# Layer-0 edge sums added on VectorE, gather row numbers held in SBUF, and receiver terms handed over by groups of four nodes

**Profiler page.** One profiled execution on the slowest core, in us unless ns is written; L12 is line 12 of the kernel. 1 busy time (PEld: TensorE's weight loads), 2 busy tenths in 40 slices (PEclk: granted clock), 3 DMA queues, 4 the chain that ended last, 5 costly groups with the idle time before them and its releaser, 6 DMA issues. The chain is left out here.

```text
span 8601.7 us, 62295 instructions
## 1 busy us (share of the span) xinstructions
PE 2602.2 (30%) x11329; PEld 1776.3 (21%) x11329; DVE 5379.9 (63%) x9193; ACT 2169.4 (25%) x5055; POOL 5284.8 (61%) x5323
## 2 busy tenths in 40 slices
PE   4677777677777767000000000005100000000000
PEld 4444444444444546000000000004100000000000
DVE  7677777677777757455565565564456555655657
ACT  3566666666666643000000000001000000000001
POOL 4566656565666563666666666647766666666654
PEclk8888888888888889555555555557555555555555
DMA  7455555555555558565565555653555565655656
GB/s 234 141 158 154 156 153 152 149 158 152 155 156 158 153 144 184 158 188 185 177 193 182 183 186 181 187 172 95 143 178 182 183 185 179 190 183 180 190 177 210
DMA packets 821679, 1467.60 MB, mean 171 GB/s; under 512 B 215770, under 2 KB 552287, under 8 KB 821085
## 3 DMA queue, kind: packets, MB, share of 16 engines
q0 software_dynamic: 250192, 671.13, 29.4%
q1 hardware_dynamic: 571404, 795.57, 27.3%
HBM read 754.20 MB, written 713.36 MB: 171 GB/s over the span
## 5 line engine op out<-in xcount | busy, mean ns | idle before, releaser
L1782 POOL DMA_INDIRECT gb_g<-table,ix_g x3126 | 2973.6, 951 | 1565.4 <-issue 940.9
L665 POOL DMA_INDIRECT gb<-table,ix x1563 | 1675.9, 1072 | 1084.1 <-DMA ix<-in_src_cols 612.9
L1888 DVE SCALAR_TENSOR_TENSOR gb_g<-gb_g,same_g,wv 128x256 f32<-128x256 f32 x3024 | 1449.9, 479 | 1308.3 <-DVE gb_g L1888 521.7
L1050 PE MATMUL pm<-ident,tl 128*4 128x128 f32 x2 | 0.7, 374 | 4680.3 <-DMA tl<-sums 4680.3
L698 PE MATMUL po<-parts,sel 128*128 128x256 f32 x3930 | 1153.9, 450 | 690.9 <-ACT ost L764 561.3
L1815 ACT ACTIVATE ww<-ee 128x132 f32<-128x132 f32 (+3 forms) x102 | 28.5, 280 | 4187.3 <-issue 2054.4
L698 PEld LDWEIGHTS po<-parts,sel 128*128 128x128 f32 x3930 | 847.8, 224 | 964.8 <-issue 722.1
L1050 PEld LDWEIGHTS pm<-ident,tl 128*4 128x4 f32 x2 | 0.2, 82 | 4681.1 <-DMA tl<-sums 4681.1
L1876 DVE TENSOR_TENSOR wv<-gb_g,ww 128x1024 f32<-128x1024 f32 x782 | 955.0, 1221 | 0.0
L837 DVE TENSOR_TENSOR pt<-gb,pt 128x256 f32<-128x256 f32 x392 | 167.4, 427 | 769.0 <-ACT pt L758 535.8
L764 ACT ACTIVATE ost<-po 128x1024 f32<-128x1024 f32 x393 | 406.3, 1034 | 487.8 <-remote 374.7
(11 more groups left out here) (291 smaller groups left out, 4166.6 us busy)
## 6 DMA issues: line engine op xcount, KB each, us to landing
sums<-gb_g SPq DMA_DIRECT2D x780, 528.0 KB
sums<-ost SPq DMA_DIRECT2D x393, 512.0 KB
gb_g<-table,ix_g POOLq DMA_INDIRECT x3126
gb<-table,ix POOLq DMA_INDIRECT x1563
table<-f SPq DMA_DIRECT2D x48, 520.0 KB
x<-in_x SPq DMA_DIRECT2D x50, 256.0 KB
at<-in_rbf SPq DMA_DIRECT2D x100, 128.0 KB
hT_d<-hT SPq DMA_DIRECT2D x49, 256.0 KB
```

Source lines behind the costliest of these rows:

```text
L665: eng.indirect_dma_start(out=gb[:, g, j, 0:4, :].rearrange("p a c -> p (a c)"), out_offset=None, in_=q.table0[:, :], in_offset=bass.Indire ...
L1782: eng.indirect_dma_start(out=gb[:, p, j, 0:FR], out_offset=None, in_=q.table1[:, :], in_offset=bass.IndirectOffsetOnAxis(ap=ix[:, p, j:j + ...
L1888: ins = eng.scalar_tensor_tensor(rows[:, t0 + t, 0:D], row, same[:, t:t + 1], wv[k % 2][:, j, :], ALU.mult, ALU.add)
```

**Old kernel.**

| what | value |
|---|---|
| time, median of 3 runs | 8603.84 us |
| the profiled execution's own time | 8603.41 us |
| its span | 8601.7 us |
| VectorE busy | 5379.9 us, 63% |
| GpSimd busy | 5284.8 us, 61% |
| TensorE matmul busy | 2602.2 us, 30% |
| ScalarE busy | 2169.4 us, 25% |
| layer 0's addition on VectorE, L808, 128x768 | 955 ns each, 393 times |
| layer 0's sums on TensorE, L698 | 450 ns each, 3930 records |
| attention row updates on VectorE, L1888, 3024 records | 1449.9 us busy, 1308.3 us idle before them |
| first use of the gathered rows on VectorE, L1858, in 3700 to 6000 us | 0.6 us idle before it in 47 blocks |

**Task.**

```python
r = jax.nn.silu(edge_rbf @ M1); r = jax.nn.silu(r @ M2); r = jax.nn.silu(r @ M3)
tpw = (r @ M4).reshape(-1, 4, C)
x0, x1 = up0[snd], up1[snd]
m0e = tpw[:, 0] * x0 * sh0[:, None] + tpw[:, 3] * jnp.einsum('ecx,ex->ec', x1, sh1) * inv3
m1e = tpw[:, 1][:, :, None] * x0[:, :, None] * sh1[:, None, :] + tpw[:, 2][:, :, None] * x1 * sh0[:, None, None]
msg0 = jax.ops.segment_sum(m0e, rcv, num_segments=n)
msg1 = jax.ops.segment_sum(m1e, rcv, num_segments=n)
...
def gat_layer(h, src, dst, W, al, ar, b):          # called twice
    feat = (h @ W).reshape(n, H, F)
    el = jnp.sum(feat * al[None], axis=-1)
    er = jnp.sum(feat * ar[None], axis=-1)
    e = jax.nn.leaky_relu(el[src] + er[dst], NEG_SLOPE)
    m = jax.ops.segment_max(e, dst, num_segments=n)
    ex = jnp.exp(e - m[dst])
    a = ex / jax.ops.segment_sum(ex, dst, num_segments=n)[dst]
    out = jax.ops.segment_sum(feat[src] * a[:, :, None], dst, num_segments=n)
    return jax.nn.elu(out + b.reshape(1, H, F)).reshape(n, H * F)
```

**Patch.** In layer 0, VectorE adds all four quarters of `msg` and `tmp`, `tmp` has two buffers instead of four, and TensorE makes four sums a step instead of five. All sender row numbers are loaded once into SBUF in an earlier stage, in place of one small load for each group of 1,024 edges, and GpSimd's loop over the blocks is unrolled. The receiver terms of the second attention layer go by groups of four nodes: the output stage of the first one writes `er_d`, reads it back as 64-byte groups, and scatters one group per index into `er_quads` (cleared during layer 0, 256 KB a block). The second layer's edges load 32 columns of `er_quads` per block, and VectorE spreads them in each block with 16 scans of 32 columns, a masking multiplication, and a reduction over the four. The first layer's edges keep the old way. The weights of layer 0's update are loaded in the stage before it.

```diff
 # layer0_edges
-                        parted = [msg[:, k % 4, j, :, :]] if j < BOTH else [msg[:, k % 4, j, :, :], tmp[:, k % 4, j, :, :]]
-                        for y in parted:
-                            ins = eng.matmul(po[:, j, :], sel[:, k % 4, j, :], y.rearrange("p a c -> p (a c)"), start=y is parted[0], stop=y is parted[-1])
+                        ins = eng.matmul(po[:, j, :], sel[:, k % 4, j, :], msg[:, k % 4, j, :, :].rearrange("p a c -> p (a c)"), start=True, stop=True)
...
-                    m = msg[:, k % 4, 0:BOTH, :, :]
-                    eng.tensor_tensor(m, m, tmp[:, k % 4, 0:BOTH, :, :], ALU.add).then_inc(s_msg.sem, 1)
+                    m = msg[:, k % 4, :, :, :]
+                    eng.tensor_tensor(m, m, tmp[:, k % 2, :, :, :], ALU.add).then_inc(s_msg.sem, 1)
...
-                        eng.wait_ge(s_sum.sem, s_sum.at(i, k - 4))
+                        eng.wait_ge(s_msg.sem, s_msg.at(i, k - 2))
...
+                        eng.wait_ge(s_sum.sem, s_sum.at(i, k - 4))
...
-                            rows(i + 1, group(k))
+                        if k == 3:
+                            eng.dma_start(blank[i, :, :], q.zeros[:, :]).then_inc(s_zq, 16)
...
-                        eng.wait_ge(s_ix[g].sem, s_ix[g].at(i))
...
-                                                   in_offset=bass.IndirectOffsetOnAxis(ap=ix[:, g, j:j + 1], axis=0)).then_inc(s_g[g].sem, 16)
-                over(eng, body)
+                                                   in_offset=bass.IndirectOffsetOnAxis(ap=q.src[:, (i * B + g) * 8 + j:(i * B + g) * 8 + j + 1], axis=0)).then_inc(s_g[g].sem, 16)
+                for i in range(SB):
+                    body(i, i == SB - 1)
 # gat_output, n == 1
+                    def again(g):
+                        eng.wait_ge(s_er[g % 2], 16 * times(g, 2))
+                        m = held_by(g)
+                        eng.dma_start(erq[0:m, g, :], by_quad(g)).then_inc(s_erq[g % 2], 16)
...
-                    eng.wait_ge(s_f, g + 1)
-                    for i, t in enumerate(tiles_of(g)):
-                        eng.indirect_dma_start(out=q.er_start, out_offset=col(q.first_idx, t), in_=f[g % F][:, i, FR:GR],
-                                               in_offset=None, bounds_check=EP - 1, oob_is_err=False).then_inc(s_sc[g % F], 16)
+                    m = held_by(g)
+                    eng.wait_ge(s_erq[g % 2], 16 * times(g, 2))
+                    eng.indirect_dma_start(out=q.er_quads, out_offset=bass.IndirectOffsetOnAxis(ap=quad_first[0:m, g:g + 1], axis=0), in_=erq[0:m, g, :],
+                                           in_offset=None, bounds_check=EP - 1, oob_is_err=False).then_inc(s_sc, 16)
 # gat_edges, n == 2, in each block on VectorE
+                    if quads_ and t0 == 0:
+                        eng.wait_ge(s_start[p].sem, placed)
+                        eng.nop(nofuse=True)
+                        for j in range(QN):
+                            for h in range(H):
+                                k_s = own(eng.tensor_tensor_scan(spread[:, j, h, :], alike[:, bass.ds(first, SBT)], starts[:, p, :, j * H + h], last[:, j, h:h + 1], ALU.mult, ALU.add))
+                        after(k_s)
+                        k_s = own(eng.tensor_copy(last[:, :, :].unsqueeze(3), spread[:, :, :, SBT - 1:SBT]))
+                        after(k_s)
+                        k_s = own(eng.tensor_tensor(spread[:, :, :, :], spread[:, :, :, :], bc(which[:, :, bass.ds(first, SBT)], 2, [P, QN, H, SBT]), ALU.mult))
+                        after(k_s)
+                        k_s = own(eng.tensor_reduce(now[:, :, :], spread[:, :, :, :].rearrange("p j h t -> p h t j"), X, ALU.add))
+                        after(k_s)
...
-                    k_el = own(eng.tensor_tensor(x, rows[:, t0:t1, D:FR].rearrange("p t h -> p h t"), held[:, :, here], ALU.add))
+                    k_el = own(eng.tensor_tensor(x, rows[:, t0:t1, D:FR].rearrange("p t h -> p h t"), now[:, :, t0:t1] if quads_ else held[:, :, here], ALU.add))
```

More of the change, by code:

```diff
@@ L33 @@
 SPARE = 4
+QN = 4
 BIG = 1.0e30
@@ L124, in program @@
         q.samep = sb(top, "samep", [P, CH])
-        q.chunk_node, q.chunk_at, q.chunk_head, q.chunk_fix = (sb(top, "chunk_" + n, [P, 1], I32) for n in ("node", "at", "head", "fix"))
+        q.chunk_node, q.chunk_at, q.chunk_head, q.chunk_fix, q.chunk_quad = (sb(top, "chunk_" + n, [P, 1], I32) for n in ("node", "at", "head", "fix", "quad"))
         q.chunk_link = sb(top, "chunk_link", [P, H])
@@ L134, in program @@
         q.stat = sb(top, "stat", [P, 4])
+        kept = top.enter_context(ExitStack())
+        q.wl = sb(kept, "wl", [P, 2, C])
+        q.wbd, q.wsd = (sb(kept, n, [P, 2, P]) for n in ("wbd", "wsd"))
+        q.wc, q.gmm = sb(kept, "wc", [P, 9]), sb(kept, "gmm", [P, 3])
         with ExitStack() as c:
@@ L143, in program @@
             q.upto = sb(c, "upto", [P, P])
+            q.zeros = sb(c, "zeros", [P, SBT * QN * H])
+            q.src = sb(c, "src", [P, T], I32)
             structure(nc, q)
@@ L154, in program @@
             layer0_norm_and_gat_nodes(nc, q)
+        kept.close()
         for n in (1, 2):
@@ L491, in node_edges @@
         cum, cut, cnt, beg, non = (sb(c, n, [P, P]) for n in ("cum_e", "cut_e", "cnt_e", "beg_e", "non_e"))
+        qc = sb(c, "qc", [P, P // QN])
+        qi = sb(c, "qi", [P, P // QN], I32)
         tr = pb(c, "tr", [P, 3, 512])[:, :, 0:P]
         line = lambda o: q.behind_d[o:o + P * P].rearrange("(t e) -> t e", e=P)
-        s_cut, s_cutT, s_cum, s_out, s_in, s_made, s_T = (q.sem("ne_" + n) for n in ("cut", "cutT", "cum", "out", "in", "made", "T"))
+        s_cut, s_cutT, s_cum, s_out, s_in, s_made, s_T, s_qi, s_qd = (q.sem("ne_" + n) for n in ("cut", "cutT", "cum", "out", "in", "made", "T", "qi", "qd"))
         dv = Count(q.sem("ne_dv"))
@@ L505, in _ @@
                 n = dv.up(eng.tensor_tensor(cnt[:, :], cum[:, :], beg[:, :], ALU.subtract))
+                k_q = dv.up(eng.tensor_tensor(qc[:, :], cum[:, QN - 1::QN], beg[:, 0::QN], ALU.subtract))
+                eng.wait_ge(dv.sem, k_q)
+                k_q = dv.up(eng.tensor_scalar(qc[:, :], qc[:, :], 0.0, SKIP, ALU.is_equal, ALU.mult))
+                eng.wait_ge(dv.sem, k_q)
+                eng.tensor_tensor(qi[:, :], qc[:, :], beg[:, 0::QN], ALU.add).then_inc(s_qi, 1)
                 eng.wait_ge(dv.sem, n)
@@ L537, in _ @@
                 eng.dma_start(beg[:, :], line(0)).then_inc(s_in, 16)
+                eng.wait_ge(s_qi, 1)
+                eng.dma_start(q.quad_d, qi[:, :]).then_inc(s_qd, 16)
+                eng.wait_ge(s_qd, 16)
 def layer0_edges(nc, q):
@@ L568, in layer0_edges @@
         po = pb(c, "po", [P, 4, D])
-        s_wz, s_w, s_m4, s_bh = (q.sem("l0_" + n) for n in ("wz", "w", "m4", "bh"))
+        s_wz, s_w, s_m4, s_bh, s_zq = (q.sem("l0_" + n) for n in ("wz", "w", "m4", "bh", "zq"))
+        blank = q.er_quads.rearrange("(p s r) c -> s p (r c)", p=P, r=SBT)
         s_at = [Signal(q.sem(f"at{m}"), inc=16, ahead=1) for m in range(2)]
         s_sh = [Signal(q.sem(f"sh{g}"), inc=16) for g in range(B)]
-        s_ix = [Signal(q.sem(f"ix{g}"), inc=16) for g in range(B)]
         s_g = [Signal(q.sem(f"g{g}"), per=8, inc=16) for g in range(B)]
@@ L630, in body @@
                             harmonics(i + 1, group(k))
-                for g in range(B):
-                    rows(0, g)
                 for m in range(2):
@@ L866, in stitch @@
         s_tl, s_hd, s_fix, s_in, s_tev, s_out, s_fin = (q.sem("s0_" + n) for n in ("tl", "hd", "fix", "in", "tev", "out", "fin"))
+        s_wz, s_w = q.sem("up_wz"), q.sem("up_w")
+        wl, wbd, wsd, wc, gmm = q.wl, q.wbd, q.wsd, q.wc, q.gmm
+        half = lambda k: slice(k * C, (k + 1) * C)
+        a = q.a
         dv = Count(q.sem("s0_dv"))
@@ L878, in _ @@
                 eng.dma_start(tl[:, :, :], q.sums0.rearrange("(g p e) c -> p g e c", p=TP, e=P)[:, :, P - 1, :]).then_inc(s_tl, 16)
+                eng.wait_ge(s_wz, 1)
+                for h in range(2):
+                    for n in range(2):
+                        eng.dma_start(wl[half(h), n, :], a[f"L0_gnn_W_lin{n}"]).then_inc(s_w, 16)
+                        eng.dma_start(wbd[half(h), n, half(h)], a[f"L0_gnn_WB{n}"]).then_inc(s_w, 16)
+                        eng.dma_start(wsd[half(h), n, half(h)], a[f"L0_gnn_Wsc{n}"]).then_inc(s_w, 16)
+                    eng.dma_start(wc[half(h), 0:5], a["L0_gnn_Wc0"]).then_inc(s_w, 16)
+                    eng.dma_start(wc[half(h), 5:9], a["L0_gnn_Wc1"]).then_inc(s_w, 16)
+                    for k, n in enumerate(("gamma0", "beta0", "gamma1")):
+                        eng.dma_start(gmm[half(h), k:k + 1], a["L0_gnn_" + n].unsqueeze(1)).then_inc(s_w, 16)
+                eng.wait_ge(s_w, 16 * 22)
             @block.vector
@@ L882, in _ @@
                 eng.memset(cb[:, :, 0:1], 0.0)
+                eng.memset(wbd[:, :, :], 0.0)
+                eng.memset(wsd[:, :, :], 0.0).then_inc(s_wz, 1)
                 def carried(x, j):
```

(96 more changed lines are left out.)

45 lines of the change are left out of this document (22 added, 23 removed).

**Estimate beforehand.** It took VectorE to pace GAT edges 2, GpSimd mostly GAT output 1, and layer 0's gather waits to be off the path; 8604 + 30 - 50 - 10 + 170, near 8745 us, range 8560 to 8930 us.

**Effect.** Run time went up by 2.3%.

The changed kernel takes 8800.92 us (median of 10 runs, 8731.86 to 8842.56) against 8605.6 us before (10 runs, 8542.76 to 8640.95): a ratio of 1.023, 95% interval [1.0194, 1.0266]. It is slower, by 195 us.

The account below looks back on a forecast made before the run.

Parts of the forecast that it names:

- loss in layer 0: Layer 0's edges, 2750 us before: fuller addition, cleared groups and dropped row-number loads together put at +30 us.
- second attention stage: GAT edges 2, 2180 us, paced by VectorE: new scans and other work 255 us, a third absorbed, +170 us.
- output stage: GAT output 1, 270 us, mostly GpSimd's: 98 scatters shrink to 25, about 100 us, half kept, -50 us.
- GpSimd's 529 us of waiting for row numbers is off the path: Layer 0's edges: VectorE hardly waits for gathers, so GpSimd's 529.4 us of waiting for row numbers is off the path.
- ScalarE waits mostly for stores: Layer 0's edges: ScalarE's 324.4 us of waiting is mostly for stores out of the four result buffers.
- The longer addition is mostly swallowed by VectorE's waits: Layer 0's edges: the fuller addition costs VectorE 125 us over 392 steps; its waits should swallow most.
- The cleared groups add stores, the dropped loads remove some: Layer 0's edges: cleared groups add stores, dropped row-number loads remove small ones; no separate size given.
- the absorbed share: GAT edges 2: a third of VectorE's added 255 us fits into its idle time, which lies between dependent operations.
- The early weights: Layer 0's update: loading its weights early gives -10 us.

Follow-up runs that it names:

- the first experiment: The changed kernel with TensorE's additions put back alone (three quarters added on VectorE, four tmp buffers): 8619.29 us, ratio 1.0002 to the kernel before.

**Why the prediction was right on the direction and on the total, and wrong on where.**

The forecast was slower, 8745 us within 8560 to 8930; 8801 us was measured, a ratio of 1.023 [1.0194, 1.0266]. The total was near by luck: a missed loss in layer 0 (119 us more than forecast) was partly made up by a second attention stage that lost less than forecast and an output stage that gained more (90 us together).

**The main cause.** The slowdown of 195 us is mostly layer 0's edges, which grew from 2786 to 2935 us. It comes from two items of the change together: the gathers no longer wait for row numbers, so GpSimd issues 16 in a row (79 runs of 16, where before 40 were of 8 and 40 of 16), and after about 7.5 us of such a run the chain TensorE-ScalarE-VectorE stands still for more than half of the time; and the fuller addition makes VectorE's own part of each step 267 ns longer, which is then not absorbed. Undoing either alone brings the stage back: 2808 us with the last additions back on TensorE, 2771 us with the loads of row numbers back. The long runs are needed for the loss but don't make it by themselves: with the additions back on TensorE the runs stay as long (820 gathers are the ninth or later of their run, 806 with all of the change), and the kernel takes 8619 us. A mere break after every 8 gathers, with all of the change kept, gives 2672 us and a kernel of 8532 us, 0.9906 [0.9883, 0.9928] of the one before; and 16 gathers in a row with the loads put back give 3017 us.

Point by point:

- "GpSimd's 529 us of waiting for row numbers is off the path": this is the step that failed. It was right that nobody waited for a gather (VectorE's wait for them is 1.6 us before and 2.0 us after). It didn't follow that the wait could go without effect: it was a brake, and it kept the runs short (558 gathers were the ninth or later of their run before, 806 after). An engine that is off the path still decided when its transfers started.
- "ScalarE waits mostly for stores": wrong. The stores land about 3 us after issue; the waits that the profile puts down to "remote" end with a late signal from TensorE, and they fall into the later part of a run of gathers.
- "The longer addition is mostly swallowed by VectorE's waits": right where the gathers are paced (the addition alone cost layer 0 8 us, and the kernel a ratio of 1.0021 [0.9999, 1.0043]), wrong beside unpaced gathers, where 105 us of work cost 127 us of the stage in one execution of each kernel, and 182 us of the whole time by the medians. Why the waits give way in the one case and not in the other is only argued: after, the progress is made in the quiet part of each cycle, where VectorE sets the pace (by the starts of ScalarE's evacuations half of the steps take 5.1 us or less, 5.8 before), and the stalled part comes on top (a tenth take over 14.4 us, 11.1 before).
- "The cleared groups add stores, the dropped loads remove some": about even. Without the stores the stage was 13 us shorter in one pair of kernels and 22 us longer in another; a stage whose work was the same in all kernels spread by 20 us.
- The output stage was forecast at -50 us and gave -70: 25 scatters instead of 98 took GpSimd from 205 to 127 us busy, and the reload of the groups made it wait for 56 us. What that wait costs the stage was not tried.
- The second attention stage was forecast at +170 us and gave +100. The work was sized well: VectorE is busy 220 us longer, against 255 forecast, where the scans that go were set against the new masks. The mis-sized term is the absorbed share, a third in the forecast and more than half in fact. Before, the row updates stood idle like this in that stage,

```profile
L1888 DVE SCALAR_TENSOR_TENSOR gb_g<-gb_g,same_g,wv 128x256 f32<-128x256 f32 x1512 | 725.0, 480 | 661.6 <-DVE gb_g L1888 270.2 <-remote 200.6 <-issue 153.8
```

and after, with the new operations behind them:

```profile
L1966 DVE SCALAR_TENSOR_TENSOR gb_g<-gb_g,same_g,wv 128x256 f32<-128x256 f32 x1512 | 725.1, 480 | 144.4 <-DVE wv L1954 48.5 <-DVE gb_g L1966 22.1 <-issue 15.5
...
L1925 DVE TENSOR_TENSOR_SCAN spread<-alike,last,starts 128x32 f32<-128x32 f32 (+1 forms) x768 | 147.0, 274 | 16.7 <-issue 15.1
L1929 DVE TENSOR_TENSOR spread<-spread,which 128x512 f32<-128x512 f32 x48 | 33.6, 700 | 65.7 <-issue 34.8 <-remote 16.0 <-DVE last L1927 14.8
L1931 DVE TENSOR_REDUCE scratch<-spread 128x128 f32<-128x512 f32 x48 | 33.6, 700 | 36.0 <-DVE spread L1929 29.4 <-issue 6.2
...
L1927 DVE COPY last<-spread 128x16 f32<-128x16 f32 x48 | 8.4, 175 | 185.2 <-remote 116.7 <-issue 68.4
```

  The updates' idle time falls by 517 us, and 304 us of idle time stand before the new scans, copy, multiplication and reduction. The waits moved rather than added up. That these waits, too, belong to the runs of gathers, which in this stage are of 32, was not tried.
- The early weights were forecast at -10 us and gave none: stitch and update together are 9 us longer. The first transpose of the update does start 7 us sooner after the stage's beginning (9.4 us, 16.6 before), and the stage gives it back later; why was not tried.

**What to carry to other kernels.**

A wait on an engine that is off the critical path may be what keeps its transfers apart: before it is removed, look at how long the runs of transfers will get without it, and at what the other engines do late in the longest runs of the trace before. Where indirect gathers run far ahead of their use, try letting the issuing engine wait for the landing of the group before; here that one wait turned a loss of 2.3% into a gain of 0.9%. Test parts of a change by pairs, too: with either of two parts taken back the loss was gone, and the first experiment by itself would have blamed the addition alone.

**What the runs showed of the hardware that was not expected.**

Late in long runs of GpSimd's indirect gathers, other engines that don't wait for them stand still. One gather of 128 rows of 1 KB goes out every 1.25 us; in the changed kernel's layer 0 ScalarE was idle 9 to 12% of the time for the first 7.5 us of a run, and 57 to 78% from then to its 20th us. In the run of gathers shown above, from 1506 to 1527 us, ScalarE's evacuation began 9.3 us after the modelled end of the matmuls that it needed, while GpSimd went on issuing. The DMA engines weren't full meanwhile: their share over layer 0 was 0.50 with the long runs (150 GB/s) and 0.54 without them (165 GB/s). The delay shows on TensorE's signals alone: of the semaphore updates that the trace kept for layer 0 after, the 2936 of ScalarE and VectorE stand within 0.01 us of their instruction's end, while of TensorE's 2% come over 1 us after the modelled end in the first 7.5 us of a run, and 82% from 7.5 to 12.5 us. The longest such delay was 17.6 us, and 3.1 us with a break after every 8 gathers. What carries the delay stays open.

TensorE's granted clock was 0.87 over layer 0 before, 0.81 after, and 0.79 with 16 gathers issued in a row. That mean isn't the cause by itself: with the fuller addition alone, in the kernel before, it was 0.82 and the stage only 8 us longer. In the run from 1506 to 1527 us it was 1.00 (2.4 GHz) from 1516 to 1520 us; TensorE stood from 1517.5 to 1525.9 us; and from 1524 to 1532 us the clock was 0.50 (1.2 GHz), and the sums of one step took 3.75 us instead of 1.99.
